# Layer-norm sums on TensorE, moved behind the down products of their step

### Which function is being tuned?

```python
def block(x, ctx):                        # x, ctx: (16, 256, 512) float32
    k = layernorm(x)                      # over the 512 channels
    x = x + wkv(time_decay, time_first, k, ctx)   # recurrence over the 256 tokens
    z = layernorm(x)                      # mean and variance over the 512 channels
    w_up   = dequant4bit(w_up_q, w_up_scale).T    # 512 -> 2048
    w_down = dequant4bit(w_down_q, w_down_scale).T # 2048 -> 512
    h = relu(z @ w_up + b_up + z @ lora_up_a @ lora_up_b)
    return x + h @ w_down + b_down + h @ lora_down_a @ lora_down_b
```

### What does the change do?

In the loop over hidden tiles, the two calls that issue the mean's and the variance's products stand behind `down(i - 2)` of their step, and no longer between `up(i)` and `down(i - 2)`. Two products each; no product, wait or buffer is added or removed.

```diff
                 u = p + 1
                 for i in range(HT):
                     up(u, ALL, i)
+                    if i >= 2:
+                        down(u, ALL, i - 2)
                     if not is_last and i == 11:
                         mean(u + 1)
                     if not is_last and i == 13:
                         variance(u + 1)
-                    if i >= 2:
-                        down(u, ALL, i - 2)
                 down(u, ALL, HT - 2)
                 down(u, ALL, HT - 1)
```

### What did one profiled run look like?

The page is one execution under the profiler, slowest core; times in us unless marked ns, Lnnn a source line. Parts: engine busy times, 40 slices in busy tenths (PEclk is TensorE's granted clock), DMA queues, the critical chain, the costliest instruction groups (busy, mean ns, idle before and its releaser), DMA issues.

```text
span 827.3 us, 10838 instructions
## 1 busy us (share of the span) xinstructions
PE 772.0 (93%) x3740; PEld 638.7 (77%) x3740; DVE 553.3 (67%) x726; ACT 322.4 (39%) x560; POOL 323.2 (39%) x297
## 2 busy tenths in 40 slices
PE   2388979969999999999999999999999999999998
PEld 2387978957878888788878888788878887888886
DVE  7889549967994599548992799549973799430001
ACT  3375643344434433434433433435343432431221
POOL 5356846514532164215432364117431453212221
PEclk9999989998999999999999999999999999999999
DMA  7245543005300521013300530032200600010001
GB/s 239 62 132 153 144 152 102 2 1 179 102 0 1 175 69 36 0 59 119 102 0 0 177 102 0 0 121 94 64 0 0 190 13 0 0 52 0 1 1 51
DMA packets 34605, 55.72 MB, mean 67 GB/s; under 512 B 8112, under 2 KB 9136, under 8 KB 34576
## 3 DMA queue, kind: packets, MB, share of 16 engines
q1 hardware_dynamic: 34576, 55.37, 21.3%
HBM read 46.94 MB, written 8.42 MB: 67 GB/s over the span
## 4 chain that ended last, share of the span: by engine, by line
PE 47%; DVE 29%; issue 9%; DMA 6%; POOL 5%; ACT 2%; SPq 1%; DVEq 0%; POOLq 0%; ACTq 0%
DVE past L922 9%; DVE den L948 8%; PE acc L1294 8%; PE y L1276 8%; PE y L1279 8%; PE acc L1296 8%; PE acc L1295 8%; PE y L1278 8%; DMA vin<-in_ctx_t 3%; DVE past L1016 2%; DVE den L942 2%; DMA scratch<-ln_row 2%; DVE kv L935 1%; DVE past L926 1%; POOL ln_row L478 1%
## 5 line engine op out<-in xcount | busy, mean ns | idle before, releaser
L522 POOL TENSOR_TENSOR h_lo<-relu,h_hi 128x512 fp32r<-128x512 f32 (+1 forms) x137 | 171.8, 1255 | 386.2 <-ACT relu L723 360.7
L717 ACT ACTIVATE h_hi<-y,bias_up 128x512 fp32r<-128x512 f32 (+1 forms) x144 | 92.0, 639 | 357.3 <-PE y L1279 355.7
L1276 PE MATMUL y<-n_hi,up_hi 128*128 128x512 f32 (+1 forms) x576 | 215.2, 374 | 8.7 <-DVE n_lo L1057 6.7
L1294 PE MATMUL acc<-h_hi,dn_hi 128*128 128x512 f32 (+1 forms) x576 | 214.3, 372 | 0.2 <-POOL h_lo L522 0.2
L1279 PE MATMUL y<-n_hi,up_lo 128*128 128x512 f32 (+1 forms) x576 | 214.4, 372 | 0.0
L1278 PE MATMUL y<-n_lo,up_hi 128*128 128x512 f32 (+1 forms) x576 | 214.1, 372 | 0.0
L1296 PE MATMUL acc<-h_lo,dn_hi 128*128 128x512 f32 (+1 forms) x576 | 212.9, 370 | 0.0
L1295 PE MATMUL acc<-h_hi,dn_lo 128*128 128x512 f32 (+1 forms) x576 | 212.5, 369 | 0.0
L1276 PEld LDWEIGHTS y<-n_hi,up_hi 128*128 128x128 f32 x576 | 109.3, 190 | 30.1 <-DVE n_lo L1057 7.1
L1278 PEld LDWEIGHTS y<-n_lo,up_hi 128*128 128x128 f32 x576 | 109.3, 190 | 21.2
L1279 PEld LDWEIGHTS y<-n_hi,up_lo 128*128 128x128 f32 x576 | 109.2, 189 | 20.8
(11 more groups left out here) (136 smaller groups left out, 687.1 us busy)
## 6 DMA issues: line engine op xcount, KB each, us to landing
vin<-in_ctx_t SPq DMA_DIRECT2D x28, 256.0 KB, 4.9
mix<-in_x_t SPq DMA_DIRECT2D x28, 256.0 KB, 3.4
x_odd<-in_x SPq DMA_DIRECT2D x20, 256.0 KB, 3.8
wq_up<-in_q_up SPq DMA_DIRECT2D x16, 256.0 KB, 2.8
wq_dn<-in_q_dn SPq DMA_DIRECT2D x16, 256.0 KB, 2.7
x_even<-in_x_t SPq DMA_DIRECT2D x16, 256.0 KB, 3.3
x_odd<-in_x_t SPq DMA_DIRECT2D x16, 256.0 KB, 3.3
out<-x_even SPq DMA_DIRECT2D x16, 256.0 KB, 5.6
```

The source lines that it names most:

```text
L522: nc.gpsimd.tensor_tensor(h_lo[s][:, part], relu[:, relu_columns(js, i)], h_hi[s][:, part].bitcast(F32), ALU.subtract).then_inc(hlo_done, 1)
L717: nc.scalar.activation(h_hi[s][:, part], y1[i % 2][:, cols], ACT.Relu, bias=bias_up[:, i:i + 1]).then_inc(hhi_done, 1)
L1276: nc.tensor.matmul(y1[i % 2][:, cols], up_hi[:, k, cut], n_hi[:, k, cols], start=(k == 0), stop=False)
L1294: nc.tensor.matmul(bank, dn_hi[:, i, cut], hi, start=begins, stop=False, skip_group_check=js != ALL)
```

### What were the times without the change?

| | |
|---|---|
| median of 3 runs | 829.87 us (829.5 to 830.0) |
| profiled execution, its own time | 829.08 us |
| its span | 827.3 us |
| PE busy | 772.0 us, 93% |
| DVE busy | 553.3 us, 67% |
| ACT busy | 322.4 us, 39% |
| POOL busy | 323.2 us, 39% |
| mean granted clock of TensorE | 0.992 |
| chain that ended last, by engine | PE 47%, DVE 29%, issue 9%, DMA 6%, POOL 5%, ACT 2% |

### What was predicted before the run?

TensorE was taken to set the pace in the steady passes, standing still once per pass for VectorE's sum_lo. Removing 6 x 0.8 = 4.8 us, with nothing given back, led to 825.1 us, range 823.8 to 827.3.

### What happened to the run time?

New time over old: 0.9928, so faster.

The changed kernel takes 822.99 us (median of 6 runs, 821.76 to 823.98), the kernel before 829.66 us (median of 6, 827.51 to 830.0). The ratio is 0.9928, with a 95% interval of 0.9914 to 0.9942, so the gain lies between 4.8 and 7.1 us. The profiled executions took 829.08 us before and 823.98 us after, with spans of 827.3 and 822.2 us; that of after happened to be the slowest of its six.

The account below looks back on a forecast made before the run.

Parts of the forecast that it names:

- Where the time was lost: TensorE ahead of the mean's products, waiting for VectorE's sum_lo: product starts lose 0.85 or 0.74 us, taken as 0.8 us per pass.
- That it lay whole on the path: All 4.8 us of TensorE's wait counts, as each pass's VectorE work starts from the pass before, not from the mean.
- That nothing was given back: Mean 1.9 us and variance 2.0 us later have room on ScalarE and VectorE; h_hi perhaps 0.3 us late, costing nothing.
- strongest rival: Later square root holds ScalarE's next h_hi and ups wait: net 6 x 1.2 = 7 us lost, 837 us; slower overall 0.04.
- The sum, 6 x 0.8 = 4.8 us: TensorE's wait ahead of the mean, 0.8 us in each of six passes, filled by down's products: 4.8 us removed.
- The level and the range: Whole kernel time forecast at 825.1 us, range 823.8 to 827.3; faster by over 0.2% given 0.86.

### Why the gain came where it was forecast, but larger

**Main cause.** TensorE works a pass in 16 steps; `up` is the block of 12 products that makes a tile of the hidden layer, and `down` the block of 12 that takes an earlier tile into the output. Six of the passes also prepare the next pair of sequences (the steady passes). In each of these TensorE stood still ahead of the two products that make the layer norm's mean, because VectorE's `sum_lo`, which they read, was not there yet. The change puts 12 products of `down`, 2.8 us, in that place. With the mean's products alone moved behind `down` the kernel took 823.31 us against 829.23 us (ratio 0.9932, 0.9918 to 0.9945), about the 822.99 us of the full change; with the variance's products alone moved it took 829.3 us (ratio 1.0, 0.999 to 1.0009). The passes at full clock are 90.3 us long with the mean moved and 91.1 to 91.2 us without.

**Where the time was lost: right.** The prediction took the wait from the starts of the products and not from the row of idle time. That matters: the idle row has 0.57 us for a wait that moved the starts by 0.84 us. It counts from the end of the last product, which lasts 0.40 us in the trace while the next one normally starts 0.23 us behind its start, and it leaves out the 0.10 us that the second product of the mean came late.

**That it lay whole on the path: right.** With the mean 12 products earlier than before, a pass without a fall of the clock grew by 2.80 us, exactly those products. VectorE was done with `sum_lo` at the same 59.4 us into the pass, so what stood behind the wait was paid in full.

**That nothing was given back: right.** The prediction's strongest rival was that the later variance holds ScalarE's next `h_hi` (the high part of a hidden tile, read out of the bank that `up` writes) and the products of `up` wait for it, which would have led to 837 us. The mean came 2.1 us later within its pass, where 1.9 us were forecast, the variance 1.9 us, and no product waited. With the variance's products another 5.6 us later the kernel still took 823.68 us. `h_hi` behind the squares started a little late, and the first product that waits for it is more than a step (5.6 us) away.

**The sum, 6 x 0.8 = 4.8 us: too small.** This term of the prediction failed, though its mechanism was right. The traces show 5.3 us in the six passes (549.34 to 544.05 us): 1.11 us in the first, 0.87 us in each of the next three and 0.78 us in each of the last two. The spacings over the pace before add up to 4.9 us (four waits of 0.84 and two of 0.75 us), so rounding to 0.8 cost 0.1 us. About 0.25 us more came in the first pass, which spent 4.9 us under the lower granted clock in place of 5.4 us. That stems from the single execution and not from the change: with the mean alone moved the first pass had 5.3 us at that clock and took 92.80 us in place of 92.58 us; against the kernel before that is 0.89 us less, close to the 0.87 us of the next passes. Some 0.03 us per pass isn't assigned.

**The level and the range: too high and too narrow.** The sum's error alone doesn't carry the time out of the forecast range: 829.87 less 5.3 us is 824.6 us, and the range went down to 823.8 us. The other failed term is the level. The sum was subtracted from 829.87 us, the median of only three runs; fifteen further runs of the same kernel have a median of 829.23 us and reach from 827.92 to 830.69 us. From there, 5.3 us lead to 823.9 us, and the range had almost nothing below that. The medians of the three kernels with the mean behind `down`, 822.99, 823.31 and 823.68 us, lie 0.2 to 0.9 us under 823.9 us. Why they do is not shown: the executions of the changed kernel alone spread from 821.76 to 823.98 us.

What the traces do show is where executions differ. The steady passes begin at 183.96 to 186.03 us in six traces, though no kernel here changed anything ahead of them. What follows is steady: from there to the end it is 636.9, 637.2 and 637.0 us in the three kernels with the mean moved behind `down`, and 642.2 and 642.1 us in the two with it between `up` and `down`. The difference of these, 4.9 to 5.3 us, is the effect as the traces have it, and it lies inside the 4.8 to 7.1 us of the measured times. All 15 executions of the three kernels have a median of 823.43 us and all 31 of the two have 829.27 us, 5.8 us apart; whether the untraced ones gained that half a microsecond more is open.

### What carries over to other kernels?

Read a wait on a pipelined TensorE from the starts of its products, and compare its length with the products that could stand in its place: here one block of 2.8 us covered a wait of 0.8 us, and the room behind was wide enough for a variance 7.5 us later than before, where the change made it 1.9 us later. Move only the product that waits; the other one, which never waited, changed nothing. When a small gain is forecast, take the level and the width of the range from as many runs of the kernel before as there are, since here the part ahead of the steady passes alone differed by 2 us between traces.

### What did the runs show of the hardware?

A longer wait can cost more than its length. With the mean's products put ahead of the `up` products of their step, 12 products earlier than in the kernel before, the starts around the wait for `sum_lo` lay 3.7 to 3.8 us apart. In five of the six steady passes TensorE then had a granted clock of 0.50, the lower level of 1.2 GHz, for 3.4 us, in four of them from about the end of the wait on and in one from 1.5 us behind it. Products started 0.43 us apart there in place of 0.23 us, and each such pass took 1.4 to 1.7 us more. With the waits of the kernel before, 0.9 to 1.0 us between starts, the clock stayed at 1.00 through passes 2 to 6. One pass with a wait of the same size, 3.77 us, kept the full clock, so at this length it can go either way.

The Trainium skill, in "TensorE: Matmul & The Clock Gate", section "HAM oscillation — how this bites in real kernels", counts the cost of such a stretch as its length times (1 - 1.2/2.4). For 3.4 us that gives an estimate of 1.7 us; measured were 1.43 us in the third pass (95.40 against 93.97 us) and 1.4 to 1.7 us in the five. The rows of the third pass account for the difference: TensorE was busy for 3.17 of the 3.40 us, and 3.17 x (1 - 0.233 / 0.43) is 1.45 us.

TensorE's pace in this kernel is 0.233 us for 512 columns at full clock, each product with a weight load of its own, in a dense stream. The same page of the Trainium skill, section "Back-to-back issue gap", has N / 2.4 + 2.5 ns for one isolated product, an estimate of 0.216 us for 512 columns; the trace is 8% above it.
